# Head means in batches 0 to 2, first exponent arguments with a bias, expert norms after the first product, expert front begun in unit 15

**Profiler page.** One profiled execution on the slowest core, in us unless ns is written; L12 is line 12 of the kernel. 1 busy time (PEld: TensorE's weight loads), 2 busy tenths in 40 slices (PEclk: granted clock), 3 DMA queues, 4 the chain that ended last, 5 costly groups with the idle time before them and its releaser, 6 DMA issues.

```text
span 185.4 us, 4278 instructions
## 1 busy us (share of the span) xinstructions
PE 161.4 (87%) x1555; PEld 120.2 (65%) x1555; DVE 140.0 (76%) x355; ACT 99.1 (53%) x243; POOL 91.0 (49%) x132
## 2 busy tenths in 40 slices
PE   6689799985999988869999967799799978699993
PEld 2356466662867656538678845689699857476681
DVE  5588899996899999999999887967825811364643
ACT  8743964378465554615576469778758742500000
POOL 5455538683146894798797981752314340000000
PEclk9999999999999999969999999999999999999999
DMA  4899870000010000000000900000000000003324
GB/s 128 254 304 327 173 136 8 5 8 2 23 31 16 12 2 9 0 5 4 0 4 0 222 8 0 4 0 0 0 4 0 2 0 4 0 4 113 113 70 156
DMA packets 14100, 9.95 MB, mean 54 GB/s; under 512 B 5480, under 2 KB 14064, under 8 KB 14080
## 3 DMA queue, kind: packets, MB, share of 16 engines
q1 hardware_dynamic: 14048, 9.68, 19.7%
q10 hardware_dynamic: 32, 0.01, 0.0%
HBM read 7.39 MB, written 2.10 MB: 51 GB/s over the span
## 4 chain that ended last, share of the span: by engine, by line
PE 44%; DVE 27%; issue 9%; POOL 6%; ACT 5%; SPq 3%; DMA 2%; ACTq 0%; POOLq 0%; DVEq 0%
PE PS L1091 8%; PE PS L997 6%; PE PS L1079 4%; PE PS L951 4%; POOL SM L473 3%; PE PS L862 3%; DVE NRM L1313 2%; PE PS L826 2%; PE PS L925 2%; PE PS L908 2%; PE PS L1062 2%; DMA X<-in_x 2%; DVE W L1283 2%; DVE VM L1123 2%; DVE SS L1354 2%
## 5 line engine op out<-in xcount | busy, mean ns | idle before, releaser
L473 POOL TENSOR_TENSOR SM<-SM,neghalf 128x16 f32<-128x16 f32 x8 | 23.5, 2937 | 9.4 <-DVE SM L1305 9.4
L951 PE MATMUL PS<-MU,QKT 128*128 128x256 f32 x64 | 15.3, 381 | 0.7 <-ACT QKT L634 0.6
L590 ACT ACTIVATE D<-PS 128x512 f32<-128x512 f32 x16 | 9.4, 596 | 11.6 <-PE PS L828 10.5
L862 PE MATMUL PS<-QKT 32*128 32x128 f32 x256 | 12.1, 305 | 3.8 <-DVE W L1283 2.0
L826 PE MATMUL PS<-late,identb 128*128 128x512 bf16 x30 | 11.7, 389 | 3.5 <-ACT W L590 2.1
L1091 PE MATMUL PS<-QKT,VE 128*128 128x256 f32 x64 | 14.6, 384 | 0.0
L513 POOL TENSOR_SCALAR QKT<-QKT,DR 128x256 f32<-128x256 f32 x16 | 7.5, 478 | 14.2 <-DVE DR L1363 14.1
L862 PEld LDWEIGHTS PS<-QKT 32*128 32x128 f32 x256 | 9.0, 193 | 8.4 <-DVE W L1283 2.9
L590 ACT ACTIVATE W<-PS 128x512 f32<-128x512 f32 x16 | 9.6, 599 | 8.9 <-PE PS L828 8.5
L1091 PEld LDWEIGHTS PS<-QKT,VE 128*128 128x128 f32 x64 | 11.9, 190 | 2.7 <-DVE QKT L1449 1.2
L951 PEld LDWEIGHTS PS<-MU,QKT 128*128 128x128 f32 x64 | 11.8, 190 | 2.6 <-issue 1.1
(11 more groups left out here) (186 smaller groups left out, 444.4 us busy)
## 6 DMA issues: line engine op xcount, KB each, us to landing
X<-in_x SPq DMA_DIRECT2D x8, 256.0 KB, 4.0
C<-in_ctx SPq DMA_DIRECT2D x16, 128.0 KB, 3.6
W<-in_L_ffn_w SPq DMA_DIRECT2D x4, 512.0 KB, 7.0
out<-QKT SPq DMA_DIRECT2D x7, 256.0 KB, 2.1
MROW<-MHL SPq DMA_DIRECT2D x24, 4.0 KB
MU<-in_L_ffn_mu SPq DMA_DIRECT2D x1, 256.0 KB, 5.9
B2R<-in_L_ffn_b SPq DMA_DIRECT2D x16, 16.0 KB, 1.7
out<-QKT SPq DMA_DIRECT2D x2, 128.0 KB, 1.8
```

Of the source, the lines that this page charges most:

```text
L473: pool.tensor_tensor(SM[:, u, 4], SM[:, u, 3], neghalf[:], ALU.pow).then_inc(gn_rs, 1)
L590: act.activation(DEC[b % 2][:, c, half:H:2, :], PS[:, arg_bank(v, half), :].rearrange("p (h i) -> p h i", h=HPC), ACT.Exp).then_inc(dec_sb, 1)
L862: mm = pe.matmul(PS[:, r, hh * P:(hh + 1) * P], QKT[rows, v, DC + hh, :], QKT[rows, v, hh, :], start=True, stop=True)
L951: mm = pe.matmul(PS[:, 1, c * ES:(c + 1) * ES], XNT[:, b % 2, k, c * P:(c + 1) * P], MU[:, k], start=(k == 0), stop=(k == DC - 1))
```

**Timings so far.**

| | before |
|---|---|
| median of 3 runs | 187.16 us (187.01 to 188.32) |
| the profiled execution, time | 187.12 us |
| its span | 185.4 us |
| TensorE matmul (PE) busy | 161.4 us, 87% |
| TensorE weight load (PEld) busy | 120.2 us, 65% |
| VectorE (DVE) busy | 140.0 us, 76% |
| ScalarE (ACT) busy | 99.1 us, 53% |
| GpSimd (POOL) busy | 91.0 us, 49% |
| granted TensorE clock, mean | 0.991 |
| chain that ended last, shares | PE 44%, DVE 27%, issue 9%, POOL 6%, ACT 5% |

**Reference program.**

```python
def attention(q, k, v):                       # q = layernorm(x), k = v = ctx_1024, 8 heads of 32
    itilde = gate_in @ Wi_w.T + Wi_b          # gate_in = concat(q, k, v)
    ftilde = gate_in @ Wf_w.T + Wf_b
    csum = cumsum(log_sigmoid(ftilde))
    Dtilde = where(tril, csum[..., :, None] - csum[..., None, :], -inf) + itilde[..., None, :]
    max_d = max(Dtilde, axis=-1)
    D = exp(Dtilde - max_d)
    Ctilde = (qh @ kh.T) * D / sqrt(32)
    maxit = maximum(abs(sum(Ctilde, axis=-1)), exp(-max_d))
    h = Ctilde @ vh / (maxit + 1e-6)
    return (h - mean(h)) / sqrt(var(h) + 1e-5) * gn_w + gn_b    # per head

def ffn(x):                                   # soft mixture of 16 experts, 16 slots each
    xn = layernorm(x) * ln_gamma + ln_beta
    logits = (xn / norm(xn) * scale) @ (mu / norm(mu, axis=0))  # 256 tokens x 256 slots
    dispatch = softmax(logits, axis=tokens)
    combine = softmax(logits, axis=slots)
    slot_in = dispatch.T @ xn
    slot_out = gelu(slot_in @ w1 + b1) @ w2 + b2
    return combine @ slot_out

x = x + attention(layernorm(x), ctx_1024, ctx_1024)             # x: 8 x 256 x 256, f32
x = x + ffn(layernorm(x))
```

**Patch.** The exponent arguments of the first unit get the key term no longer by two matmuls for each half. It is transposed once (`first_columns`, tile `GTT`) and goes in as the bias of eight exponentials, one for each head. The norms of the expert keys (`floor_mu`, `unit_mu`, `mu_norms`, `mu_factors`) and the second unit of head means move from ahead of the first product into unit 0. Head means 3 to 7 come in batches 0 to 2, and GpSimd's centring with them. Three PSUM banks of the expert part are changed, so that the transposes of expert batch 0 run in unit 14, and its logits and the transposes of batch 1 in unit 15; the expert loop then begins at k = 2. On VectorE `rowmax(0)` comes ahead of the last post step and of statistics, and the layer norm steps of the last two batches come later in the loop. The divisions of the dispatch weights of batches 0 and 1 move from GpSimd to VectorE. The diff, with the declarations left out:

```diff
@@ -278,11 +281,13 @@
-            return {(0, 1): 6, (1, 1): 5}.get((v, half), 4)
+            return {(0, 1): 6, (1, 1): 5, (3, 1): 5}.get((v, half), 4)
...
-            return 4 if (b, c) == (NB - 1, NC - 1) else 5
+            return 1 if (b, c) == (NB - 1, NC - 1) else 5
+
+        XTB, LB, ECTB = 7, 4, 0
@@ -330,9 +335,11 @@
                     sp.dma_start(MROW[a:a + 1, b % 2], MHL[hb, b // GB, a, :]).then_inc(rows_in[b % 2], 16)
-                if b == 1 or b == GB:
-                    sp.wait_ge(split, 2 * NS * (b // GB + 1))
-                for k in range(2 if b else 0):
+                if b == GB:
+                    sp.wait_ge(split, 2 * NS * 2)
+                if b == 0:
+                    sp.wait_ge(split, 2 * NS)
+                for k in range(2):
                     hk = slice(H * (b % GB) + HPC * k, H * (b % GB) + HPC * k + HPC)
@@ -450,12 +457,10 @@
                     late_mask()
+            head_mask()
+            recon_matrix()
             pool.wait_ge(mu_in, 16)
             pool.tensor_tensor(MUQ, MU[:], MU[:], ALU.mult).then_inc(musq, 1)
-            head_mask()
-            pool.wait_ge(mu_max, 1)
-            pool.tensor_tensor(MUR[:], MUR[:], neghalf[:, 0:EC], ALU.pow).then_inc(mu_rs, 1)
-            recon_matrix()
             centre(0)
@@ -487,13 +492,13 @@
             ev(1)
+            pool.wait_ge(mu_max, 1)
+            pool.tensor_tensor(MUR[:], MUR[:], neghalf[:, 0:EC], ALU.pow).then_inc(mu_rs, 1)
...
             for b in range(NB):
-                if b == 0:
-                    centre(2)
                 pool.wait_ge(s_ps, NC * b + NC)
@@ -502,13 +507,14 @@
                     lnrs(b - 3)
-                if b < 5:
-                    centre(b + 3)
+                for n in ((2, 3, 4), (5, 6), (7,))[b] if b < 3 else ():
+                    centre(n)
                 if 4 <= b < NB - 1:
...
                 pool.wait_ge(edt_step, b + 1)
+                pool.wait_ge(edt_n, EC * b)
                 for k in range(EC):
@@ -516,16 +522,14 @@
             head_rs(NB - 1)
-            dnorm(0)
             lnrs(NB - 3)
             norm(NB - 4)
-            dnorm(1)
+            norm(NB - 3)
             lnrs(NB - 2)
-            norm(NB - 3)
             dnorm(2)
+            dnorm(3)
             lnrs(NB - 1)
             norm(NB - 2)
-            dnorm(3)
             dnorm(4)
@@ -578,9 +582,21 @@
             softplus(0)
-            for t in range(10, NT):
+            for t in range(12, NT):
                 qk_copy(t)
+            act.wait_ge(gtt_ps, 1)
+            act.copy(GTT[:], PS[:, 2, 0:GH]).then_inc(gtt_sb, 1)
             token_rows(0)
+
+            def first_decay(half):
+
+                act.wait_ge(arg_ps, half + 1)
+                act.wait_ge(gtt_sb, 1)
+                for j in range(HPC):
+                    h = HPC * half + j
+                    ex = act.activation(DEC[0][:, 0, half + 2 * j, :], PS[:, arg_bank(0, half), j * P:(j + 1) * P],
+                                        ACT.Exp, bias=GTT[:, h:h + 1])
+                ex.then_inc(dec_sb, 1)
@@ -620,22 +636,25 @@
                     act.wait_ge(l_ps, b - 1)
-                act.copy(XNT[:, b % 2].rearrange("p k n -> p (k n)"), PS[:, 0, :]).then_inc(xnT_sb, 1)
+                act.copy(XNT[:, b % 2].rearrange("p k n -> p (k n)"), PS[:, XTB, :]).then_inc(xnT_sb, 1)
...
                 if b == 0:
-                    act.wait_ge(s_ps, NT)
-                    act.wait_ge(qf_sb, NB)
+                    act.wait_ge(s_ps, 5 * NC)
+                    act.wait_ge(qf_sb, 5)
                 if b >= 2:
...
                 for c in range(NC):
-                    act.activation(LSB[:, b % 2, c], PS[:, 1, c * ES:(c + 1) * ES], ACT.Copy,
+                    act.activation(LSB[:, b % 2, c], PS[:, LB, c * ES:(c + 1) * ES], ACT.Copy,
                                    scale=SS[:, b, 3, c:c + 1]).then_inc(l_sb, 1)
...
                 act.wait_ge(rowmax_sb, b + 1)
+                if b == 0:
+                    act.wait_ge(s_ps, NT)
+                    act.wait_ge(qf_sb, NB)
                 if b >= 2:
@@ -658,13 +677,9 @@
-            act.wait_ge(rows_one, 1)
-            act.wait_ge(split, 2 * NS)
-            for k in range(2):
-                act.dma_start(GROW[NS:KR, 0, k, :], GHL[HPC * k:HPC * k + HPC, 0]).then_inc(rows_in[0], 16)
+            first_decay(0)
             gate_sum(1)
-            decay(0, 0)
-            decay(0, 1)
+            first_decay(1)
             decay(1, 0)
@@ -673,10 +688,15 @@
                     token_rows(1)
+                if v == NT - 2:
+                    xnt(0)
                 if c == 1:
...
                     heads(b - 1, c)
+                if v == NT - 1:
+                    lsb(0)
+                    xnt(1)
                 if v + 2 < NT:
@@ -684,25 +704,27 @@
-            for k in range(NB + 5):
+            for k in range(2, NB + 5):
                 if 3 <= k <= NB + 2:
                     edt(k - 3)
-                if 2 <= k <= NB + 1:
+                if 3 <= k <= NB + 1:
                     ecb(k - 2)
...
                     xnt(k)
-                if k == 0:
+                if k == 2:
                     heads(NB - 1, 0)
...
                     lsb(k - 1)
-                if k == 1:
+                if k == 2:
+                    ecb(0)
+                if k == 3:
                     sqn(NB - 4)
...
                     sqn(NB - 3)
-                if k == 5:
+                if k == 6:
                     sqn(NB - 2)
@@ -760,8 +782,8 @@
             def mu_norms():
-                pe.wait_ge(bg_sb, 1)
                 pe.wait_ge(musq, 1)
+                pe.wait_ge(dec_sb, 2)
                 for e in range(EC):
@@ -770,8 +792,9 @@
                 pe.wait_ge(mu_rs, 1)
+                pe.wait_ge(dec_sb, 4)
                 for e in range(EC):
-                    mm = pe.matmul(PS[:, 5, ES + e * P:ES + (e + 1) * P], MUR[:, e:e + 1].to_broadcast([P, P]), ident[:],
+                    mm = pe.matmul(PS[:, 5, e * P:(e + 1) * P], MUR[:, e:e + 1].to_broadcast([P, P]), ident[:],
                                    start=True, stop=True)
@@ -806,7 +829,6 @@
             gates(5)
-            mu_norms()
             qk_transposes(14)
@@ -819,7 +841,9 @@
                     pe.wait_ge(rowsT_sb, 2)
+                elif k == 7:
                     pe.wait_ge(mu_step, DC)
+                    pe.wait_ge(dec_sb, 4)
                 else:
@@ -829,18 +853,20 @@
+            def first_columns():
+                pe.wait_ge(row_step, 5)
+                pe.transpose(PS[:, 2, 0:GH], G[0:GH, 0, 0:P], ident[0:GH, 0:GH]).then_inc(gtt_ps, 1)
+
             def args_direct(half):
...
                 else:
-                    pe.wait_ge(mu_max, 1)
+                    pe.wait_ge(bg_sb, 1)
                 bank = arg_bank(0, half)
...
                           late[:].unsqueeze(1).to_broadcast([P, HPC, P]), start=True, stop=False)
-                pe.matmul(PS[:, bank, :].rearrange("p (j i) -> p j i", j=HPC), G[:, 0, 0:P],
-                          ident[:, HPC * half:HPC * half + HPC].unsqueeze(2).to_broadcast([P, HPC, P]), start=False, stop=False)
                 for j in range(HPC):
@@ -915,12 +942,12 @@
                 bank = rec_bank(b, c)
-                if bank == 4:
-                    pe.wait_ge(dec_sb, 4 * NB)
+                if bank == 1:
+                    pe.wait_ge(c_sb, NT)
                 elif NC * b + c >= 1:
...
                 if b == 0 and c == 0:
-                    pe.wait_ge(dec_sb, 4)
+                    pe.wait_ge(dec_sb, 8)
                 for hh in range(2):
@@ -934,21 +961,24 @@
                 if b == 0:
-                    pe.wait_ge(c_sb, NT)
-                    pe.wait_ge(mu_step, DC)
+                    pe.wait_ge(qf_sb, NB)
+                    pe.wait_ge(kv_sb, NB)
                 for k in range(DC):
                     for c in range(NC):
-                        tr = pe.transpose(PS[:, 0, k * SEQ + c * P:k * SEQ + (c + 1) * P],
+                        tr = pe.transpose(PS[:, XTB, k * SEQ + c * P:k * SEQ + (c + 1) * P],
                                           xnb(b)[:, c, k * P:(k + 1) * P], ident[:])
...
                 pe.wait_ge(xnT_sb, b + 1)
+                if b == 0:
+                    pe.wait_ge(dec_sb, 4 * NB)
+                    pe.wait_ge(mu_step, DC)
                 if b >= 1:
...
                     for k in range(DC):
-                        mm = pe.matmul(PS[:, 1, c * ES:(c + 1) * ES], XNT[:, b % 2, k, c * P:(c + 1) * P], MU[:, k],
+                        mm = pe.matmul(PS[:, LB, c * ES:(c + 1) * ES], XNT[:, b % 2, k, c * P:(c + 1) * P], MU[:, k],
                                        start=(k == 0), stop=(k == DC - 1))
@@ -967,12 +997,12 @@
                 if b == 0:
-                    pe.wait_ge(hb_sb, NT)
+                    pe.wait_ge(c_sb, NT)
                 if b >= 1:
...
                     for c in range(NC):
```

(79 more changed lines are left out.)

**Predicted.** The prediction took VectorE as the limit in front and middle, and at the join waits behind VectorE work, then soon ScalarE. It summed 2.5 + 2.0 = 4.5 us, from 187.16 to 182.7 us, range 179.5 to 186.5.

**Outcome.** The kernel now needs 0.88% more time.

The kernel after took 189.34 us (median of 9 runs, 188.06 to 191.23) against 187.16 us before (9 runs, 186.65 to 188.71). The ratio is 1.0088, 95% interval 1.005 to 1.0127: a little slower, clear of the measurement's uncertainty. The profiled execution's span went from 185.4 to 187.4 us.

A forecast was written before the change was run, and what follows sets the result against it.

The forecast's parts named there:

- The first product 2 us earlier: Front, limited by VectorE: with key norms and a unit of head means behind it, the first product starts about 2 us earlier.
- The removed work has room between 38 and 45 us: VectorE work removed from the front lands there; busy 5.05 of 7.00 us, VectorE has room for about 1.95 us.
- the prediction's row: Profile row cited for the front: the reductions alone of a unit of head means take VectorE 0.66 us at 30.27.
- Taking head means out of the full stretch gives 2 to 4 us of it back: Middle, 60 to 82 us, VectorE busy 21.41 of 22.00: moving three batches' head means out removes some 2 to 4 us.
- The 2.5 us counted for start and middle together: Gain counted as kept from the earlier first product and the head means taken out of the middle: 2.5 us.
- The join gives 2.0 us: Join of heads and expert part: earlier transposes and logits, and the maximum ahead of statistics, gain 2.0 us before ScalarE limits.
- the wait of the row maximum, 1.82 us: Join: the row maximum of the first scaled logits starts only at 109.32, behind other VectorE work, 1.82 us late.
- The way to a loss: Crowded units 0 to 2 and last batches' late statistics delay GpSimd's powers and TensorE: 188.2 us; slower by over 1%: 0.08.

**Why the prediction was wrong.**

The forecast was 182.7 us, 4.5 us faster; the kernel took 189.34 us, ratio 1.0088 (1.005 to 1.0127). The main cause is that the norms of the expert keys were moved behind the first product. (A product here is VectorE's multiplication of scores and decays, one for each of 16 units; the join is the stretch from the last product to the last column maximum of the expert part.) Without its edits to the join, the change took 188.35 us (ratio 1.0041 to the kernel before, 0.9996 to 1.0087); with nothing but the key norms put back it took 186.39 us (0.9931, 0.99 to 0.9963), and its last product started at 97.3 us instead of 99.6. The whole change with only the norms put back was not run.

**The first product 2 us earlier.** It came 0.8 us earlier (32.93 against 33.71 us). Of the 2 us, 0.8 were lost ahead of it: the subtraction that makes the gate rows took 1.23 us instead of 0.41, while GpSimd, by its new order, squared the expert keys. With the key norms, and that squaring, put back, it took 0.41 us again. A second loss ahead of it was left out of the sum: the change also puts two more of ScalarE's copies of queries and keys in front of its logarithm for the gate rows, which ended 4.7 us behind the gate sums instead of 3.7 us, and VectorE waited 1.64 us for it. No run put those copies back. The 0.8 us is one trace's figure: in three more kernels with the same program up to here the first product came at 32.1, 32.6 and 33.3 us, 0.4 to 1.6 us earlier than before.

**The removed work has room between 38 and 45 us.** This step failed, and it decided the sign. It took the moved work as bare duration and the stretch's idle time as one reserve. The work was put ahead of the third product, and there VectorE had no room: from the first product to the third it was busy for 6.54 of 6.68 us before. After, it had 3.16 us more work there (9.70 us), two more units of head means (from start to start 1.14 and 1.54 us for the last two, where the prediction's row had 0.66 us for one part of a unit) and the norms. Two things more were missed. A moved step brings its waits. The floor of the norms now stands in VectorE's program ahead of the second product, and it needs sums that TensorE makes only behind the state of batch 0, which waits for GpSimd: 1.69 us of idle VectorE, and 0.62 us more for the factors. Work and waits together are 5.47 of the 5.60 us by which the stretch grew, from 6.68 to 12.28 us. With only the norms put back, and the join as before, it took 10.04 us instead of 12.79: the 1.69 us of wait and 1.07 us of VectorE work were gone. And the idle time had a place. Of about 1.95 us, 1.78 were one wait, in the kernel before, for ScalarE's exponentials:

```profile
44.99 1.22 DVE L1283 TENSOR_TENSOR W<-PS,W 128x1024 f32<-128x1024 f32 x1 [1.78 <-ACT W L590]
```

It stood in front of the fourth product, and the moved work was put in front of the second and third. The third product, for which TensorE now waited 2.70 us, went from 40.4 to 45.2 us. TensorE's lower granted clock behind that wait does not explain the difference that the norms make: it was 0.66 from 45 to 50 us with the late norms, and 0.85 from 38 to 45 and 0.87 from 45 to 50 us with the norms back, an estimated 1.7 us of full clock missing either way.

**Taking head means out of the full stretch gives 2 to 4 us of it back.** As a mechanism this was right: the delay fell from 5.0 us at the eighth product to 1.4 at the last, 3.6 us, and between these two VectorE was busy for 34.85 of 35.83 us before and 31.54 of 32.23 us after. But it gave back what the same means had cost before. With the means alone put back (and the late norms kept, without the join), the fifth product started 3.1 us earlier, at 52.1 instead of 55.2 us, and the last one at 99.6 us either way. The 2.5 us counted for start and middle together came out as 1.4 us of loss.

**The join gives 2.0 us.** It lost about 0.6 us: from the last product to the last column maximum it took 48.2 us instead of 47.6. The step took the wait of the row maximum, 1.82 us, for a cost of the path. The maximum did come 2.6 us earlier, at 106.73 us, but its reader on ScalarE stood behind the scaling of batch 1 and started at 111.44 us, where before it started at 110.03. Nor could the start in units 14 and 15 take much out of the join. Only four transposes, 0.66 us, ran ahead of the last product; the rest of the moved matmuls stood behind it still, and ahead of the last head's reconstruction, whose GpSimd power went from 107.69 to 113.23 us. That this order is not the whole limit was seen by repair. The kernel before with the join's edits alone and with the last head first and the row exponentials ahead of the scaling had that power at 108.3 us, and took 47.9 us from the last product to the last column maximum. TensorE is busy for 42.47 of the 47.6 us of before there (41.82 of 48.2 after), so 5.1 us were idle, but spread over single waits of 1.2 us at most. Which chain of engines sets the length is not shown; in the eight kernels measured here it lay between 47.6 and 48.2 us. Nor is it shown what the divisions of two batches' dispatch weights, moved to VectorE with the join, cost there.

**The way to a loss.** It named crowded first units and late statistics, 188.2 us. The place was right for the first. The late statistics were not it: with them in the order of before the whole change took 189.53 us (ratio 1.0127, 1.0042 to 1.0213), and the join 48.2 us as with them late. Open stays why the kernel before with the join's edits alone measured 1.0053 (1.0011 to 1.0096), as its trace shows only 0.2 us of loss in the join; the other 0.8 us of it came ahead of unit 14, with the granted clock at 0.72 from 45 to 50 us, in a part that the edit leaves alone.

**What to carry to other kernels.**

When work moves to "where the engine has idle time", find the one wait that makes this idle time, and put the work directly in front of that instruction; in front of any other it delays what follows, as it did here (no run placed the work in front of the right one, so what that gains is not measured). Before a step with inputs from other engines is moved down an in-order queue, follow those inputs: the step is as late as the latest of them, and all that stands behind it is too. An earlier producer is worth something only if its reader's queue gets to it earlier as well.

**What the runs showed of the hardware.**

GpSimd can hold up VectorE on quite small operations. In the kernel after, from the timeline:

```profile
24.97 1.03 POOL L463 TENSOR_TENSOR NRM<-MU 128x512 f32<-128x512 f32 x1
25.05 1.23 DVE L1214 TENSOR_TENSOR G<-GT,RES 32x256 f32<-32x256 f32 x1
26.32 0.68 DVE L1220 TENSOR_TENSOR_SCAN M<-G 32x256 f32<-32x256 f32 x1
```

and the same subtraction with the key norms put back, where no GpSimd operation runs beside it:

```profile
24.17 0.41 DVE L1190 TENSOR_TENSOR G<-GT,RES 32x256 f32<-32x256 f32 x1
24.62 0.68 DVE L1196 TENSOR_TENSOR_SCAN M<-G 32x256 f32<-32x256 f32 x1
```

The subtraction starts 0.08 us behind GpSimd's square, which ends at 26.00 us, and itself ends at 26.28. That is 0.82 us more than its own 0.41. The Trainium skill, "SBUF — State Buffer", section "Terms", says that VectorE and GpSimd arbitrate for a port pair that is held for a full instruction, so that the loser blocks. By that rule the subtraction ends only behind the square, and the trace agrees.

A wait of TensorE can cost a second time, but it need not. In the kernel after it waited 2.70 us at 46.49 us, the mean granted clock from 45 to 60 us was 0.89 of the 2.4 GHz level, and 16 score matmuls took 1.24 us instead of 0.73. With the key norms back it waited 2.55 us at 43.10 us, and the mean granted clock from 38 to 45 us was 0.85, with 1.24 us for the next 16 score matmuls. Other traces show that such a wait does not settle it. With the late statistics of the join put back, TensorE waited 3.20 us at 47.34 us and the clock stayed at 1.00, with 0.73 us for the 16 matmuls. And in two kernels whose programs are the same here it waited 1.76 us at 43.5 us; from 45 to 50 us the one had 1.00 (the kernel before) and the other 0.72 (the kernel before with the join's edits alone), and its fifth product came at 51.7 us instead of 50.4.
